# Half of the probability tiles transposed by VectorE blocks and DMA, scores in 64-row tiles, in a transformer with experts

### What does this kernel compute?

```python
for i in range(L):
    q, k, val = split(h @ W_qkv[i])             # heads of 64
    kr = r @ W_r[i]
    AC = einsum('bqhd,bkhd->bhqk', q + u, k)
    BD = einsum('bqhd,khd->bhqk', q + v, kr)
    prob = softmax((AC + BD) * inv_sqrt_d)
    vec = einsum('bhqk,bkhd->bqhd', prob, val)
    h = layer_norm(h + vec @ W_o[i], ...)
    h = layer_norm(relu(h @ W_ff1[i] + b_ff1[i]) @ W_ff2[i] + b_ff2[i], ...)
```

### Which lines change?

Of a pair's eight tiles, the first four (s = 0 to 3, queries 0 to 255 of both heads) are no longer transposed on TensorE: VectorE transposes them in 32x32 blocks into `blocks`, and 16 DMAs on SyncE's queue, 64 KB each, move the blocks between partition quadrants into `moved`. The other four go through TensorE, one PSUM bank and a ScalarE copy. The tile order alternates between the two heads. q and k are kept in their own 64-row halves (no stacking, no doubling); a pair of tiles takes six matmuls with 64 rows each, three for each head, issued in turn to two banks. Score banks are now four. prob_v takes sixteen matmuls of 256 columns for eight of 512, all in one place (s = 3). Some waits for weights stand later.

```diff
-        q_st = sb("q_st", [P, 2, 2, S], F32R)
+        q_hi = sb("q_hi", [P, 2, S], F32R)
+        q_lo = sb("q_lo", [P, 2, S], F32R)
-        k_hi = sb("k_hi", [P, 2, 2, S], F32R)
-        k_lo = sb("k_lo", [P, 2, 2, S], F32R)
+        k_hi = sb("k_hi", [P, 2, S], F32R)
+        k_lo = sb("k_lo", [P, 2, S], F32R)
-        prob_t = sb("prob_t", [P, 2, 2, T, S])
+        prob_t = sb("prob_t", [P, 2, T, 2, 4, 2, Q])
+        blocks = sb("blocks", [P, 2, 4, T, 2, 2, Q])
+        moved = sb("moved", [P, 4, T, 2, 2, Q])
-        (psS0, psS1, psS2, psT0, psT1, psV, psA, psB) = bank
+        (psS0, psS1, psS2, psS3, psT, psV, psA, psB) = bank
...
+                def move_blocks(w):                       # SyncE
+                    sp.wait_ge(s_blk, blk_count)
+                    sp.wait_ge(s_pv, pv_count)
+                    for d in range(4):
+                        for a in range(4):
+                            b = (a + d) % 4
+                            sp.dma_start(moved[b * Q:(b + 1) * Q, a], blocks[a * Q:(a + 1) * Q, w % 2, b])\
+                              .then_inc(s_mov[a], 16)
...
-                    for i in range(4):                    # GpSimd, k_low
-                        a, r, to = i // 2, halves[i // 2], halves[(i + 1) // 2 % 2]
-                        pool.tensor_tensor(k_lo[to, p % 2, a, :], k_sum[r, :], ...)
+                    pool.tensor_tensor(k_lo[:, p % 2, :], k_sum[:], k_hi[:, p % 2, :].bitcast(F32),
+                                       ALU.subtract).then_inc(s_klo, 1)
...
-                    for a, r in enumerate(halves):        # ScalarE, q_high and k_double
-                        act.activation(q_st[r, p % 2, a, :], psA[r, :], ...)
-                        act.activation(k_hi[halves[1 - a], p % 2, a, :], k_hi[r, p % 2, a, :] ...)
+                    act.activation(q_hi[:, p % 2, :], psA[:], ACT.Identity, bias=u_col[:, p:p + 1])
...
-                            if j % 2 == 0:
-                                copy_even(it, j)
+                            if s >= 4:
+                                copy_turned(it, j)        # ScalarE
...
+                    if j >= N_PROB and j % 8 < 4:         # VectorE, least
+                        dve.wait_ge(s_T, it * NB + (w - 1) * 4 + j % 4 + 1)
+                    if j % 8 >= 4:
+                        dve.wait_ge(s_blk, it * NB + w * 4 + j % 4 + 1)
+                def turn_blocks(it, j):
+                    dve.wait_ge(s_exp, it * NT + j + 1)
+                    if j % 8 == 0:
+                        dve.wait_ge(s_pv, it * HP + w + 1)
+                    dve.transpose(blocks[:, w % 2, :, :, h, t, :].rearrange("p b c i -> p c b i"),
+                                  prob[:, j % N_PROB, :].rearrange("p (c b i) -> p c b i", c=T, b=4))
...
+                            if s < 4:
+                                turn_blocks(it, j)
                             if j + AHEAD < NT:
                                 least(it, j + AHEAD)
-                            if j % 2 == 1:
-                                copy_odd(it, j)
...
                 def scores(it, j):                        # TensorE
-                    pe.matmul(psS[j % 3][:], q, k_hi[:, w % 2, a, :], start=True, stop=False)
-                    pe.matmul(psS[j % 3][:], q, k_lo[:, w % 2, a, :], start=False, stop=True)
+                    if j >= N_SC:
+                        pe.wait_ge(s_max, it * NT + j - 2)
+                    for i, (left, right) in enumerate(((q_hi, k_hi), (q_hi, k_lo), (q_lo, k_hi))):
+                        for a, r in enumerate(halves):
+                            mm = pe.matmul(psS[(j + a) % N_SC][:], left[r, w % 2, q], right[r, w % 2, :],
+                                           start=(i == 0), stop=(i == 2))
                 def transposes(it, j):
                     pe.wait_ge(s_exp, it * NT + j + 1)
+                    pe.wait_ge(s_ca, it * NB + j // 8 * 4 + j % 4 + 1)
...
+                    for g in (1, 0):                      # prob_v
+                        if g == 0:
+                            for a in range(4):
+                                pe.wait_ge(s_mov[a], (it * HP + w) * 64 + 1)
+                        for n in range(T):
+                            for h, r in enumerate(halves):
+                                right = moved[:, :, n, h] if g == 0 else prob_t[:, p % 2, n, h]
+                                to = psV[r, g * 2 * P:(g + 1) * 2 * P]
+                                mm = pe.matmul(to.rearrange("p (t a i) -> p a t i", t=2, a=4),
+                                               v_tok[:, n, c], right, start=(n == 0), stop=(n == T - 1))
...
-                            if j + AHEAD < NT:
-                                scores(it, j + AHEAD)
-                            transposes(it, j)
+                            if j % 2 == 0 and j + N_SC < NT:
+                                scores(it, j + N_SC)
+                            if s >= 4:
+                                transposes(it, j)
...
-                            if w >= 1 and s in (2, 4):
-                                for n in range(s - 2, s - 0):
-                                    prob_v(it, w, n)
+                            if w >= 1 and s == 3:
+                                prob_v(it, w)
```

More of the change, by code:

```diff
@@ L353, in transformer @@
         z_feat = sb("z_feat", [P, S])
-        landing = prob_t[:, 0].rearrange("p a c q -> p (a c q)")
-        qk_raw = landing[:, 0:2 * H * DH]
-        v_raw = landing[:, 2 * H * DH:3 * H * DH]
+        qk_raw = prob_t[:, 0].rearrange("p c h a t i -> p (c h a t i)")
+        v_raw = blocks[:, 0].rearrange("p b c h t i -> p (b c h t i)")[:, 0:H * DH]
+        w_raw = (qk_raw[:, 0:H * DH], qk_raw[:, H * DH:], v_raw)
         r_raw = kr_feat[:, HP - 2:, :].rearrange("p h s -> p (h s)")
         ff = attn[:, HP // 2:, :]
-        (psS0, psS1, psS2, psT0, psT1, psV, psA, psB) = bank
-        psS, psT = (psS0, psS1, psS2), (psT0, psT1)
-        bias_bank = (psS2, psT0)
+        (psS0, psS1, psS2, psS3, psT, psV, psA, psB) = bank
+        psS = (psS0, psS1, psS2, psS3)
+        bias_bank = (psS2, psT)
         halves = (slice(0, DH), slice(DH, P))
         v_at = {(4, 5): (4,), (4, 6): (5, 6), (4, 7): (7,)}
-        v_bank = (psT0, psT1, psA, psS2, psA, psB, psA, psA)
+        v_bank = (psS2, psS3, psT, psA, psA, psB, psA, psA)
         ff1_at = {(2, 6): (0, 1), (3, 5): (2,), (3, 6): (3,)}
@@ L481, in _ @@
-                load_tail(L - 1)
-                sp.wait_ge(s_T, L * B * NT)
+                    if w == 0:
+                        sp.wait_ge(s_o, it + 1)
+                        load_o(sp, l)
+                    if w == 3:
+                        sp.wait_ge(s_f1c, (it + 1) * FB)
+                        load_f1(sp, l)
+                    if w == 5:
+                        sp.wait_ge(s_f2, it + 1)
+                        load_f2(sp, l)
+                    if w == 7:
+                        sp.wait_ge(s_hn, it + 1)
+                        load_rows(sp, l)
@@ new lines, in move_blocks @@
+                def move_blocks(w):
[6 more added lines that the diff above has]
+                              .then_inc(s_mov[a], 16)
+                    sp.reg_add(blk_count, blk_count, 4)
+                    sp.reg_add(pv_count, pv_count, 1)
@@ new lines, in layer @@
+                def layer(l, last):
+                    for w in range(HP):
+                        move_blocks(w)
+                        load_tail(l, w)
+                    with sp.Fori(1, B - 1) as b:
+                        for w in range(HP):
+                            move_blocks(w)
+                    for w in range(HP):
+                        if w == HP - 1 and not last:
+                            sp.wait_ge(s_ksum, (l + 1) * B * HP)
+                            load_r(sp, l + 1)
+                        move_blocks(w)
+                    if not last:
+                        load_raw(sp, l + 1)
@@ L484, in _ @@
+                blk_count, pv_count = sp.alloc_register("blk_count"), sp.alloc_register("pv_count")
+                sp.reg_mov(blk_count, 4)
+                sp.reg_mov(pv_count, 2)
+                for a in range(4):
+                    sp.sem_inc(s_mov[a], 1)
+                with sp.Fori(0, L - 1) as l:
+                    layer(l, False)
+                layer(L - 1, True)
+                sp.wait_ge(s_T, L * B * NB)
+                sp.wait_ge(s_blk, L * B * NB)
                 sp.wait_ge(s_xlo, L * B + 1)
@@ L552, in _ @@
                         pool.wait_ge(s_split_hi, l * 3 + part + 1)
-                        pool.tensor_tensor(lo, landing[:, part * n:(part + 1) * n], hi.bitcast(F32),
-                                           ALU.subtract).then_inc(s_split, 1)
+                        pool.tensor_tensor(lo, w_raw[part], hi.bitcast(F32), ALU.subtract)\
+                            .then_inc(s_split, 1)
                     with pool.Fori(0, B) as b:
                         it = l * B + b
```

(122 more changed lines are left out.)

58 lines of the change are left out of this document (18 added, 40 removed).

### What does the profiler show before the change?

How to read it: one execution, slowest core, us unless ns; L and a number is a source line. 1 busy time by engine, 2 the same in 40 slices (tenths; PEclk the granted TensorE clock), 3 DMA queues, 4 the chain that set the end, 5 groups by cost and what they waited for, 6 DMA issues and landing times. The chain is left out here.

```text
span 2525.2 us, 45701 instructions
## 1 busy us (share of the span) xinstructions
PE 2377.4 (94%) x13516; PEld 1641.1 (65%) x13516; DVE 1752.0 (69%) x4418; ACT 1773.4 (70%) x3701; POOL 930.2 (37%) x806
## 2 busy tenths in 40 slices
PE   7999999998999999999999999989989999987998
PEld 3667666665666666665666666656666666656997
DVE  6768777676767676777767677767767776775124
ACT  5768777786867686877868686768768686844452
POOL 5434343433434344434334343425333443422000
PEclk8999999999999999999999999999999999998999
DMA  2000000001000000000000000000000000030000
GB/s 79 14 12 1 2 1 1 2 9 35 5 12 1 2 1 2 1 35 10 10 8 1 2 1 2 1 35 9 10 8 1 2 1 2 1 93 2 1 0 18
DMA packets 36409, 27.44 MB, mean 11 GB/s; under 512 B 10744, under 2 KB 32640, under 8 KB 35584
## 3 DMA queue, kind: packets, MB, share of 16 engines
q1 hardware_dynamic: 36096, 23.64, 3.4%
HBM read 22.59 MB, written 1.05 MB: 9 GB/s over the span
## 5 line engine op out<-in xcount | busy, mean ns | idle before, releaser
L738 DVE CUSTOM_DVE_ANT_0 prob<-bank,kr_bias 128x512 f32<-128x512 f32 x1024 | 693.7, 684 | 420.8 <-PE bank L922 413.8
L615 ACT ACTIVATE prob<-prob,neg_max 128x512 f32<-128x512 f32 x1024 | 738.1, 721 | 338.6 <-DVE neg_max L738 316.9
L526 POOL TENSOR_TENSOR k_lo<-k_sum,k_hi 64x512 fp32r<-64x512 f32 x512 | 654.7, 1279 | 533.4 <-DVE k_hi L731 503.3
L930 PE MATMUL bank<-ident,prob 128*128 128x128 f32 x4096 | 612.7, 273 | 20.8 <-DVE prob_t L745 18.9
L930 PEld LDWEIGHTS bank<-ident,prob 128*128 128x128 f32 x4096 | 499.5, 140 | 171.4 <-issue 28.7
L947 PE MATMUL bank<-prob_t,v_tok 128*64 128x512 f32 x2064 | 500.7, 609 | 0.8 <-DVE prob_t L745 0.8
L921 PE MATMUL bank<-k_hi,q_st 128*128 128x512 f32 x1024 | 481.2, 470 | 0.1
L922 PE MATMUL bank<-k_lo,q_st 128*128 128x512 f32 x1024 | 402.6, 393 | 0.0
L745 DVE COPY prob_t<-bank 128x512 f32<-128x512 f32 x512 | 351.2, 686 | 20.6 <-PE bank L930 20.6
L622 ACT ACTIVATE prob_t<-bank 128x512 f32<-128x512 f32 x512 | 300.1, 586 | 51.2 <-PE bank L930 48.4
L534 POOL COPY rec_wide<-rec 128x512 f32<-128x512 f32 x128 | 78.9, 616 | 631.7 <-DVE rec L751 631.7
(11 more groups left out here) (173 smaller groups left out, 2909.5 us busy)
## 6 DMA issues: line engine op xcount, KB each, us to landing
prob_t<-in_L_attn_W_qkv SPq DMA_DIRECT2D x4, 1024.0 KB, 4.9
o_w<-in_L_attn_W_o SPq DMA_DIRECT2D x5, 512.0 KB, 3.7
f_w<-in_L_attn_W_ff SPq DMA_DIRECT2D x10, 256.0 KB, 2.7
kr_feat<-in_L_attn_W_r SPq DMA_DIRECT2D x4, 512.0 KB, 3.2
prob_t<-in_L_attn_W_qkv SPq DMA_DIRECT2D x4, 512.0 KB, 5.9
kr_bias<-in_L_ffn_W SPq DMA_DIRECT2D x1, 2048.0 KB, 8.7
kr_bias<-in_L_ffn_W SPq DMA_DIRECT2D x4, 512.0 KB, 9.7
h_tok<-in_L_attn_x SPq DMA_DIRECT2D x4, 256.0 KB, 4.2
```

Source lines behind the costliest of these rows:

```text
L526: pool.tensor_tensor(k_lo[to, p % 2, a, :], k_sum[r, :], k_hi[r, p % 2, a, :].bitcast(F32), ALU.subtract)\
L615: act.activation(prob[:, j % N_PROB, :], prob[:, j % N_PROB, :], ACT.Exp, scale=-1.0, bias=neg_max[:, j % N_PROB:j % N_PROB + 1], accum_ou ...
L738: dve.tensor_tensor_reduce(prob[:, j % N_PROB, :], psS[j % 3][:], kr_bias[:, 2 * w + a, :], -SCALE, 3e38, ALU.add, ALU.min, neg_max[:, j % ...
L930: mm = pe.transpose(psT[j % 2][:, n * P:(n + 1) * P], prob[:, j % N_PROB, n * P:(n + 1) * P], ident[:])
```

### What were the times without the change?

| | |
|---|---|
| median of 3 runs | 2534.62 us (2531.99 to 2536.73) |
| the profiled execution, its span | 2527.1 us, 2525.2 us |
| busy share PE, PEld, DVE, ACT, POOL | 94%, 65%, 69%, 70%, 37% |
| score tiles, pairs of heads | 1024, 128 |
| output projection of attention (line 970), first and last start | 59.5 us, 2257.9 us |
| VectorE copy of a transposed tile (line 745) | x512, mean 686 ns |
| VectorE rest of q (line 719), rounding of k (line 731), half tiles | x256 mean 750 ns; mean 422 ns |
| ScalarE doubling of k (line 600), rounding of q (line 593), half tiles | x256 mean 630 ns; x256 mean 677 ns |
| GpSimd rest of k (line 526), quarter of a pair | x512, mean 1279 ns |
| DMA load of 1024 KB, issue to landing | 4.9 us |

### Faster or slower?

Run time went up by 1.4%.

| | before | after |
|---|---|---|
| median | 2533.3 us | 2566.86 us (2565.32 to 2571.19) |
| span of the profiled execution | 2525.2 us | 2565.5 us |
| TensorE busy, and the rest of the span | 2377.4, 147.8 us | 2222.6, 342.9 us |
| mean granted clock | 0.975 | 0.959 |

The ratio is 1.0135, with a 95% interval of 1.0116 to 1.0154: the kernel is slower by 1.35%, little but clear of the noise. TensorE is busy 155 us less, but idle 195 us more.

A forecast was written before the change was run, and what follows sets the result against it. TensorE was taken as the bound in attention, until another engine or a handover binds. From 2535 us, 350 us of TensorE work less and 150 us of waits more gave 2335 us, range 2200 to 2600 us.

The forecast's parts named there:

- TensorE gives up 350 us: Whole kernel: transposes 270 us less, scores 120 us less, shorter prob_v matmuls 40 us more; about 350 us less on TensorE.
- new waits return 150 us: Second half of a pair: single bank, ScalarE alone copying, some 6 us against under 4 us of TensorE work; 150 us.
- the DMAs stay hidden: Each pair: 16 issues at 0.39 us, 6.2 us plus a landing, should fit in nearly a whole pair's time, about 14 us.
- TensorE was the bound: Attention: TensorE busy 482 of 500 us, VectorE 369, ScalarE 378, so only what leaves TensorE shortens the kernel.
- the rows' halves run side by side: Scores: six 64-row matmuls for two tiles run side by side in 0.70 us, where four matmuls took 0.94 us.
- the strongest way to slower: Scores: 64-row matmuls run one after another, 240 us more; with waits of 60 us, 2605 us; chance of slower overall 0.26.
- The transposes that leave: Four tiles of each of 128 pairs lose their TensorE transposes, 0.53 us a tile: 270 us less.
- prob_v in 16 short matmuls: prob_v: shorter matmuls cost some 0.3 us a pair more, 40 us.
- the 64-row matmuls as a gain: Scores: six 64-row matmuls in place of four for two tiles save 120 us.
- a swap for copies of like size: VectorE: its block transposes replace copies of like size, while doubled k and half-tile passes go.

### Why was the prediction wrong?

The measured median is 2566.9 us after 2533.3 us, slower by 1.35%. The forecast was 2335 us: TensorE gives up 350 us, new waits return 150 us, and the DMAs stay hidden. The main cause of the outcome is that TensorE's relief was only 155 us and its idle time grew by 195 us (page: busy 2377.4 to 2222.6 us, the rest of the span 147.8 to 342.9 us). So two steps of the forecast failed: the size of the relief (350 us), and the path, on which only the single bank was to make TensorE wait. Most of the new idle time comes from three chains in each pair of heads: VectorE's order of work before q_lo (the rest of the next pair's q), the round of 16 DMAs that fills the one buffer `moved`, and the one PSUM bank handed between TensorE and ScalarE. With the VectorE transposes halved the kernel took 2526 us, with 4 of 16 DMAs 2526 us, with both 2450 us, and with ScalarE's copies out of the single bank halved too 2398 us. Even that last run, which leaves out much of the moved, turned and copied data, is 63 us above the forecast. No run showed a kernel that does all the work and is faster than the one before.

In what follows, attention runs 16 batches (four in each of four layers), and a batch has eight pairs of heads, w0 to w7; prob_v is the product of a pair's turned tiles with v.

1. *Right: TensorE was the bound, and the rows' halves run side by side.* Two 64-row matmuls take 0.24 us, as one of 128 rows. The Trainium skill, TensorE: Matmul & The Clock Gate, "Part 3: Packing small matmuls — row/col tiling", says that matmuls that use only part of the array's rows can run at once, each at its own tile position; the trace agrees. So the strongest way to slower that the prediction named (one after another, 2605 us) did not happen. The kernel was slower all the same, by other ways than this one.

2. *Wrong in size: the relief of TensorE, 350 us.* The transposes that leave were priced at 0.53 us a tile from one distance in the timeline that ended at the start of prob_v. Ahead of prob_v they do take that, but ahead of 128-row matmuls of 512 columns only 0.36 us; the mean over a batch is 0.42 us (26.9 us for 64 tiles). Those that stay rose to 0.54 us (17.4 us for 32). So 9.5 us a batch is saved, 152 us, and not 270. The scores gave 5.5 us a batch (35.3 to 29.8), 89 us against 120. All other matmuls except prob_v (projections, feed-forward, the spreading of reciprocals) rose from 36.4 to 42.2 us a batch, 93 us, a term the prediction did not have. With 128-row score matmuls they take 39.3 us, so half of the rise goes with the 64-row matmuls; but the time at the lower clock falls in that run too, and the two were not parted. prob_v in 16 short matmuls cost nothing (30.1 and 29.7 us a batch), where 40 us were put. Together: 152 + 89 + 6 - 93 = 154 us, the 155 us of the page.

3. *Wrong in kind: the 64-row matmuls as a gain.* With four 128-row matmuls in their place the kernel took 2534 us, 33 us less, at almost the same TensorE time in a batch (118.4 against 119.0 us). What they save in the scores is lost beside them. The 33 us show as 20 us less of waits for the DMAs (14.4 against 34.5 us) and 14 us less of TensorE's busy time (2208.3 against 2222.6 us), with less time at the lower clock (172 against 214 us). The DMA waits fall together with the time in which SyncE issues the 16 DMAs: 10.0 us a round in the median against 10.8, with 72 issues over 0.9 us against 114. Why fewer issues are long is open.

4. *Missing: VectorE in the first half of a pair.* The prediction called the block transposes a swap for copies of like size, and in size it is one (694 for 686 ns). But the copies were spread over the pair's eight tiles, and the four transposes stand in the first four, with the two passes that make k's parts and ahead of the rest of q. In three of eight pairs (w0, where TensorE has only a part of the output projection to do, and w1 and w6, where VectorE also takes the statistics of a normalisation) TensorE waits 2.4, 1.65 and 1.65 us for q_lo, 91.5 us in all. VectorE's low average use (61%) does not show this. Halving the transposes alone, which brings q_lo earlier, took 40 us off the kernel.

5. *Wrong in size: the DMA round "6.2 us plus a landing".* The issues were priced by a load of weights (0.39 us). These took 0.59 us each in the median, mostly started 0.63 us apart, and now and then one took over 0.9 us, so that a round's issues last 10.8 us in the median (10.0 to 12.3), not 6.2 us. The last one lands 2.0 us after its issue starts. From the first issue to the last landing a round takes 12.4 us in the median in w1 and w2, 11.5 us in w3. `moved` is a single buffer, so the 1.9 us in which prob_v reads it are added: 13.4 to 14.3 us, where from one prob_v to the next 13.6 to 15.0 us pass. In 60 of the 128 rounds (most of those of w1, w2, w3 and w6) prob_v on `moved` starts within 0.3 us of the landing: there the DMAs are not hidden, they set its time. The waits put down to them are only 34.5 us, since TensorE spends the rest of the round on other work or in other waits. Making the rest of q one tile earlier on VectorE shows the exchange: q_lo's waits fell from 91.5 to 19.5 us, the DMAs' rose from 34.5 to 82.4 us, and the time stayed at 2560 us.

6. *Right in kind: one bank between TensorE and ScalarE.* The forecast put all new waits here, 150 us; they are 71.2 us, against 18.9 for the copies before. Halving ScalarE's copies took 51 us off the kernel once the other two were relieved. The Trainium skill, TensorEngine Tiling (Array Packing), "PSUM Bottleneck", warns that tiling speeds up TensorE but not the emptying of PSUM and advises both ScalarE and VectorE for it. The 71.2 us fit this only in part: the waits are at the bank of the transposes, which are not tiled. The change went from two banks and both engines to one bank and ScalarE alone; no run parts the bank from the engine.

7. *Missing: the lower clock after idle gaps.* In 15 of 16 batches the granted clock went to 0.50 for some 3 us at or soon after the 2.4 us wait for q_lo in w0; after the waits of 1.65 us it did so in 4 of 32 cases, as at 926 us. In all the lower level lasted 214 us against 126 before; 88 us more at half the speed are, as an estimate, at most 44 us of TensorE's time. With transposes and DMAs both cut no wait for q_lo was over 1.4 us and none was followed by the lower level; it lasted 155 us in all, and TensorE was busy 43 us less for the same instructions.

The pairs at the seam between batches and the two ends of attention carry the loss: in a batch that does not begin a layer, w1 to w7 gained 3.8 us together and w0, which holds the seam, lost 5.8 us. Of the 40 us between the two profiled spans, 9 come before the end of the first pair (TensorE begins the first layer 4.5 us later, behind one more clearing of a buffer, and then meets the q_lo wait) and 11 after the last reciprocal, where the last prob_v waits 4.1 us for its DMAs with nothing else to do and then runs at the lower clock.

### What carries over to other kernels?

When work is taken off the full engine, look at the order of each other engine in the stretch where the work is put, not at its mean use: add up what it must do before the one result that the full engine waits for. A round over a single buffer (all issues, the landing, the use) has to be compared with the length of a stage as one chain, with the issue time taken from transfers of the same kind. If two such chains are both near the length of the stage, relieving one alone returns less than its share: here 40 and 41 us alone, 117 us together. And a price that is read from one place in a timeline should be checked at others: here 0.53 us ahead of one kind of matmul and 0.36 us ahead of another.

### What did the runs show of the hardware?

- A 64 KB DMA from 32 partitions to 32 others in SBUF took SyncE 0.51 us (least) and 0.59 us (median) to issue, 1 in 18 took over 0.9 us, and a round of 16 took 10.0 to 12.3 us, where the issue of a 512 KB load of weights took 0.39 us; it landed 2.0 us after its issue began.
- VectorE's transpose in 32x32 blocks took 694 ns for 128x512 float32 and 428 ns for 128x256.
- A tile's four transposes on TensorE took in the median 0.36 us ahead of a 128-row float32r matmul in the kernel before (0.41 in the changed kernel with 128-row scores), 0.53 us ahead of the 64-column matmuls of prob_v and 0.58 us ahead of 64-row ones; the first and the last 64-row pair of six matmuls took 0.33 and 0.32 us where the one between took 0.24.
- The granted clock went to 0.50 with 15 of 16 waits of 2.4 us and with 4 of 32 of 1.65 us; with 0 of 48 of at most 1.4 us.
